# Graph attention and diffusion on one core: leaky slope moved to ScalarE, a last step with its own order, a wait at its use, idle matmuls at both ends

## The chip, the cores and the metric

One core of a Trainium2 chip runs the whole program. The metric is device time in microseconds (us), lower is better. The core has a matrix engine (TensorE, PE in the profile, with its weight loads as PEld), a vector engine (VectorE, DVE), an engine for pointwise functions (ScalarE, ACT), a general one (GpSimd, POOL), and SyncE (SP), which issues transfers. Each engine runs its own queue of instructions in order; engines wait for one another by semaphores. Matrix products land in PSUM banks of 128x512 f32, and everything else lives in SBUF.

## The reference, cut to what matters

There are 16 graphs of 512 nodes with 256 features. Each goes through two layers, each followed by a residual sum and a layer norm.

```python
# layer 0: attention over 8 heads of 64, plus terms from the adjacency
qkv = (x @ W_qkv).reshape(B, N, HEADS, 3, DIM_HEAD)
...
attn = jax.nn.softmax(dots, axis=-1) * LA
attn = attn + LG * adj + LD * jnp.exp(-dist)
out = jnp.einsum('bhij,bhjd->bhid', attn, v)
...
# layer 1: edge weights, row-normalized, applied twice to the features
e = jax.nn.leaky_relu(sj[:, None, :] + si[:, :, None] + ab[0], negative_slope=0.2)
alpha_matrix = A * jnp.exp(e)
transition = alpha_matrix / (jnp.sum(alpha_matrix, axis=-1, keepdims=True) + 1e-12)
for k in range(Wk.shape[0]):
    H = H + Xk @ Wk[k] + bk[k]
    Xk = jnp.einsum('bij,bjd->bid', transition, Xk)
return jax.nn.relu(H)
...
x = _layernorm(x + _L0_gnn_ref(...), axis=-1)
x = _layernorm(x + _L1_gnn_ref(...), axis=-1)
```

## The kernel before, in words

A product of f32 matrices is made as three matmuls of a high and a low part (`split_product`, L465 to L467): high times high, low times high, high times low. Each factor that is made on the chip is therefore split first: ACT writes the high part (L688), DVE subtracts it and writes the low part (L875). A low part is nearly always the last thing that PE waits for.

The program is a row of steps. Step -1 prepares weights and the first query and key, step 0 is layer 0 of graph 0, steps 1 to 15 do layer 0 of one graph and layer 1 of the graph before it side by side, and step 16 is layer 1 of graph 15 alone. Every step has 32 slots, one for each attention unit (512 columns of scores for 128 rows of a head). In a slot every engine does what the unit asks for: PE makes the scores for two units at once (`score_pair`, L584), DVE masks them and finds the row's maximum (L844), ACT takes the exponent and its sum (L747), DVE inverts the sum (L853) and adds the adjacency terms (`add_edges`, L857), PE transposes the result (L594), ACT copies it out (L755), and seven slots later PE multiplies by the values (`weigh`, L617).

Between these, hand-written tables of (slot, job, index) put the other work: `LAYER0_JOBS` and `LAYER1_JOBS` give PE's jobs, `LAYER0_SIDE` and `LAYER1_SIDE` the work without a matmul. `Plan` sorts them, and each engine goes through the same slots. A PE job takes one of three PSUM banks in turn (`RING`) and waits until the job three before it has been read.

Layer 1 of a graph goes: `out_product` (PE) and `mix` (DVE, L920), row statistics (L906), `reciprocal_root` (POOL, L996 and L998), `normalize0` (ACT, L725), `x1_transpose` (PE, L510), `hop0` (PE; DVE reads it at L930 and L931), `source_score` (PE, L554), then the edge weights: `edge_score` adds the two node scores (ACT Identity, L710), `leaky` takes max(x, 0.2 x) (DVE, L914), `alpha_exp` exponentiates (ACT, L714) and multiplies by the adjacency (POOL, L1033), `alpha_split` splits (ACT high, L721; POOL low, L1027). `diffuse2` and `diffuse1` (PE) apply the weights; after `diffuse2` DVE makes `hop` (L937 to L943), and it is split again; after `diffuse1` come the relu, residual and statistics (L948, L954, L958), `normalize1` (ACT, L730), and the store (SP, L419). In step 16 the same tables run without any layer 0 work between them.

At its start POOL waits for the load of `b_out` (`pool.wait_ge(b_out_loaded, 16)`) ahead of everything else that it does, `edge_sum` for graph 0 (L1022) included.

Of the kernel before, what the change touches and what calls it, by code (L numbers as in the profile page):

```python
# [5 lines left out]
P = 128  # L6
# [8 lines left out]
DH = 64  # L15
# [32 lines left out]
    (16, "edge_score", 0), (16, "leaky", 0), (16, "edge_score", 1), (16, "edge_score", 2), (16, "alpha_exp", 0),  # L48
    (16, "leaky", 1), (16, "alpha_exp", 1), (17, "edge_score", 3), (17, "leaky", 2), (17, "leaky", 3),
# [10 lines left out]
SPLITS = ("x_split", "query", "key", "x1_transpose", "hop12", "head_split", "hop1_split")  # L60
SETUPS = ("setup_hop0", "setup_hop12", "setup_out")
WEIGHTS_SLOT = 25
NORM_LAG = 1
RING = 3
X_BIAS_SLOT = 14
SLOTS = range(32)


class Plan:


    def __init__(self, layer0, layer1, following, first=False):
        jobs = ((LAYER0_JOBS if layer0 else []) + (LAYER1_JOBS if layer1 else []) + (NEXT_JOBS if following else []) +
                (FIRST_JOBS if first else []))
        side = ((LAYER0_SIDE if layer0 else []) + (LAYER1_SIDE if layer1 else []) +
                (NEXT_SIDE if following else []) + (FIRST_SIDE if first else []))
# [14 lines left out]
    def follow(self, previous):  # L91

        self.previous = previous
        self.offset = previous.offset + len(previous.jobs) if previous else 0
        self.bank = {j[1:]: (n + self.offset) % RING for n, j in enumerate(self.jobs)}

# [13 lines left out]
LAST = Plan(False, True, False)  # L110
# [38 lines left out]
def graph_layers(nc, x, x_t, adj, adj_t_dram, nodemask, mask_cols, w_qkv, w_out, b_out, w_v_t, b_v, att_w, att_b, w_k, b_k, out):  # L149
# [7 lines left out]
    BUFS = 4  # L157
    assert UNITS == len(SLOTS) and UNITS % BUFS == 0 and NT == 4 and KT == 2 and HT == 4 and HOPS == 3 and N == 512

    ctx = ExitStack()  # L160
    with ctx:
# [96 lines left out]
        turned_bank = [ctx.enter_context(nc.psum_tensor(f"turned_bank{i}", [P, 512], F32)) for i in range(2)]  # L258
        out_bank = ctx.enter_context(nc.psum_tensor("out_bank", [P, 512], F32))
# [5 lines left out]
        def row_tile(u):  # L265
            return u // 2 % NT

        def parts(name, index):
# [8 lines left out]
                "hop1_split": lambda: (hop_hi[:, rows2, 0:D], hop_lo[:, rows2, 0:D]),  # L277
                "head_split": lambda: (head_hi[:, index, :], head_lo[:, index, :]) if index < HT - 1 else
# [10 lines left out]
        def whole(plan, name, index):  # L289
# [3 lines left out]
            if name == "x_split":  # L293
                return x_turned[:, index, :]
            if name == "head_split":
                return out_bank[:, :] if index < HT - 1 else halves(out_bank)
# [39 lines left out]
        leaky_written = layer1_only("leaky_written", NT)  # L336
# [10 lines left out]
        out_written = layer1_only("out_written", 1)  # L347
        out_stored = every("out_stored", 1)
# [17 lines left out]
        constants = sem("constants")  # L366

# [7 lines left out]
        def _(sp):  # L375
# [77 lines left out]
            store_graph(B, B - 1)  # L453
            out_stored.wait(sp, B, 1, 16)
# [3 lines left out]
        def _(pe):  # L458
# [12 lines left out]
            pe.wait_ge(ident_written, 1)  # L471

# [10 lines left out]
            def begin(plan, s, name, index):  # L483

                n = plan.order[name, index] - RING
                if n >= 0:
# [15 lines left out]

            def job(plan, s, name, index):
                done = job_done.sem
                b = begin(plan, s, name, index)
                if name == "x1_transpose":
                    for t in range(NT):
                        if index == 0:
# [27 lines left out]
                elif name == "out_product":  # L536
                    if index == 0:
# [33 lines left out]
                last.then_inc(done, 1)  # L571

# [16 lines left out]
            def turn(s, back, u):  # L589
# [3 lines left out]
                for j in range(NT):  # L593
                    last = nc.tensor.transpose(turned_bank[u % 2][:, tile(j)], probs[:, u % BUFS, tile(j)], ident[:, :])  # L594
                last.then_inc(probs_turned.sem, 1)

            def weigh(s, plan, back, pair, half):
# [12 lines left out]
                turned_written.wait(pe, s, 2 * NT * pair + NT * half + NT, back=back)  # L610
                cols = slice(half * 2 * P, (half + 1) * 2 * P)
                for j in range(NT):
                    for head in range(2):
# [3 lines left out]
                        last = nc.tensor.matmul(out_bank[head * DH:(head + 1) * DH, cols], weights,  # L617
# [458 lines left out]
```

## Time and profile before

| | us |
|---|---|
| median of 3 runs | 1646.32 (1643.53 to 1646.58) |
| the profiled execution | 1640.66 |
| its span | 1638.9 |
| PE busy | 1513.6 (92%) |
| DVE busy | 1382.1 (84%) |
| ACT busy | 1088.0 (66%) |
| POOL busy | 365.4 (22%) |

The span is what the trace covers, from its first to its last instruction; the device time of the same execution is 1.8 us more. Busy shares are means over steps of different kind. A step can be found in the trace by its first instruction on DVE (`column_bias`, L827): step 0 starts at 23.75 us, step 1 at 104.19, step 4 at 300.10, step 14 at 1379.99, step 15 at 1477.02, and the last step's work follows from about 1574.

### The profile page before, as it was taken

The page shows a single profiled execution, that of the slowest core. Times are in us where ns is not written, and L with a number is a line of the kernel's source. Part 1 is how long each engine was busy: PE and PEld are TensorE (multiplying, and loading weights), DVE is VectorE, ACT ScalarE, POOL GpSimd, SP SyncE. Part 2 cuts the span into 40 slices and gives each one's busy share as a digit, 9 for nine tenths or more (in the row PEclk, how much of TensorE's full clock was granted, in tenths as well). Part 3 has the DMA queues.
Part 4 walks back from the last instruction along what each step waited for, and adds up shares of the span by engine and source line. Part 5 has one row for each costly group of instructions (what it writes and reads, how often), then busy time and mean ns, then how long its engine had stood idle before and what let it go on. Part 6 is the DMA issues. An engine that isn't in the chain of part 4 may idle for free.

```text
span 1638.9 us, 29460 instructions
## 1 busy us (share of the span) xinstructions
PE 1513.6 (92%) x10060; PEld 1131.6 (69%) x10060; DVE 1382.1 (84%) x3931; ACT 1088.0 (66%) x2433; POOL 365.4 (22%) x326
## 2 busy tenths in 40 slices
PE   6889999999999999999999999999999999999966
PEld 4557777767776767777767777677777767777755
DVE  5878979798897988979798898988979798897944
ACT  4767667586666767667586666767667577666732
POOL 1012213141131312213141131313113141120302
PEclk9999999999999999999999999999999999999987
DMA  4101010110101102011110102011110110100100
GB/s 143 67 20 54 26 49 27 54 40 27 41 27 54 40 28 59 20 55 27 54 39 27 45 23 67 27 45 43 33 41 27 54 40 27 54 14 27 27 14 13
DMA packets 45156, 65.34 MB, mean 40 GB/s; under 512 B 3536, under 2 KB 23632, under 8 KB 45008
## 3 DMA queue, kind: packets, MB, share of 16 engines
q1 hardware_dynamic: 45008, 63.46, 12.8%
q8 instruction: 82, 1.34, 0.3%
q14 instruction: 66, 0.54, 0.1%
HBM read 55.06 MB, written 8.39 MB: 39 GB/s over the span
## 4 chain that ended last, share of the span: by engine, by line
DVE 37%; issue 34%; PE 24%; ACT 2%; POOL 1%; SPq 1%; DMA 0%; ACTq 0%; DVEq 0%; POOLq 0%
DVE probs L857 8%; PE job_bank L465 5%; PE job_bank L466 5%; PE job_bank L467 5%; PE out_bank L617 4%; DVE x_lo L875 3%; PE score_bank L584 3%; PE turned_bank L594 3%; DVE hop_lo L875 2%; DVE edge L914 2%; DVE row_inv L853 2%; DVE exp_bias L844 2%; DVE hop L943 2%; DVE k_lo L875 2%; DVE y L954 2%
## 5 line engine op out<-in xcount | busy, mean ns | idle before, releaser
L747 ACT ACTIVATE probs<-probs,exp_bias 128x512 f32<-128x512 f32 x512 | 369.8, 722 | 211.2 <-DVE exp_bias L844 211.1
L857 DVE SCALAR_TENSOR_TENSOR probs<-probs,row_inv,edge_row 128x512 f32<-128x512 f32 x512 | 453.2, 885 | 18.2
L844 DVE CUSTOM_DVE_ANT_0 probs<-score_bank,column_bias,row_neg_scale 128x512 f32<-128x512 f32 x512 | 381.7, 746 | 102.2 <-issue 74.1
L755 ACT ACTIVATE turned<-turned_bank 128x512 f32<-128x512 f32 x512 | 303.6, 593 | 181.8 <-PE turned_bank L594 181.8
L594 PE MATMUL turned_bank<-ident,probs 128*128 128x128 f32 x2048 | 297.9, 277 | 35.0 <-DVE probs L857 34.9
L594 PEld LDWEIGHTS turned_bank<-ident,probs 128*128 128x128 f32 x2048 | 236.0, 141 | 94.2 <-DVE probs L857 62.5
L1022 POOL TENSOR_TENSOR edge_row<-edge_row,adj_row 128x512 f32<-128x512 f32 x64 | 83.4, 1304 | 604.5 <-ACT edge_row L702 585.7
L617 PE MATMUL out_bank<-turned,value 128*64 128x256 f32 x1536 | 188.6, 388 | 0.0
L465 PE MATMUL job_bank<-hop_hi,edge_hi 128*128 128x256 f32 (+1 forms) x512 | 153.1, 299 | 18.5 <-DVE hop_lo L875 14.6
L584 PE MATMUL score_bank<-k_hi,q_hi 64*128 64x512 f32 x512 | 128.6, 498 | 35.5 <-DVE k_lo L875 29.8
L467 PE MATMUL job_bank<-hop_hi,edge_lo 128*128 128x256 f32 (+1 forms) x512 | 145.4, 284 | 0.0
L466 PE MATMUL job_bank<-hop_lo,edge_hi 128*128 128x256 f32 (+1 forms) x512 | 145.0, 283 | 0.0
L617 PEld LDWEIGHTS out_bank<-turned,value 128*64 128x64 f32 x1536 | 102.3, 137 | 58.4 <-issue 16.3
L465 PE MATMUL job_bank<-x_hi,wqkv_hi 128*128 128x512 f32 x256 | 118.6, 463 | 16.6 <-DVE wqkv_lo L795 9.4
L465 PEld LDWEIGHTS job_bank<-hop_hi,edge_hi 128*128 128x128 f32 x512 | 97.4, 190 | 44.8 <-issue 27.0
L1033 POOL TENSOR_TENSOR edge<-edge,adj_t 128x512 f32<-128x512 f32 x64 | 88.5, 1393 | 172.4 <-ACT edge L714 172.4
L584 PEld LDWEIGHTS score_bank<-k_hi,q_hi 64*128 64x128 f32 x512 | 48.3, 184 | 110.0 <-issue 62.1
L466 PE MATMUL job_bank<-x_lo,wqkv_hi 128*128 128x512 f32 x256 | 107.0, 418 | 0.0
L467 PE MATMUL job_bank<-x_hi,wqkv_lo 128*128 128x512 f32 x256 | 106.9, 418 | 0.0
L996 POOL TENSOR_TENSOR rstd<-var,neg_half 128x4 f32<-128x4 f32 x32 | 32.5, 1017 | 333.5 <-DVE var L869 333.5
L1027 POOL TENSOR_TENSOR edge_lo<-edge,edge_hi 128x512 fp32r<-128x512 f32 x64 | 96.6, 1519 | 39.6 <-ACT edge_hi L721 39.6
L584 PE MATMUL score_bank<-k_hi,q_lo 64*128 64x512 f32 x512 | 103.4, 398 | 0.0
(125 smaller groups left out, 3144.9 us busy)
## 6 DMA issues: line engine op xcount, KB each, us to landing
adj_row<-in_adj_dram SPq DMA_DIRECT2D x16, 1024.0 KB, 6.4
adj_t<-in_adj_t_dram SPq DMA_DIRECT2D x64, 256.0 KB, 2.7
x_turned<-in_x_t_dram SPq DMA_DIRECT2D x16, 512.0 KB, 4.4
mix<-in_x_dram SPq DMA_DIRECT2D x16, 512.0 KB, 4.0
out_dram<-y SPq DMA_DIRECT2D x16, 512.0 KB, 3.1
adj_t<-in_L_gnn_W_qkv_dram SPq DMA_DIRECT2D x2, 512.0 KB, 5.8
mask_in<-in_nodemask_dram SPq DMA_DIRECT2D x16, 64.0 KB, 3.4
edge<-in_L_gnn_W_qkv_dram SPq DMA_DIRECT2D x1, 512.0 KB, 8.2
```

The costliest lines, as they stand in the source:

```text
L465: nc.tensor.matmul(dst, a_hi, b_hi, start=(n == 0), stop=False)
L466: nc.tensor.matmul(dst, a_hi, b_lo, start=False, stop=False)
L467: last = nc.tensor.matmul(dst, a_lo, b_hi, start=False, stop=(n == len(pairs) - 1))
L584: last = nc.tensor.matmul(score_bank[head][:, :], q[rows, pair % 2, cols], k[rows, pair % 2, :], start=(step == 0), stop=(step == 2))
L594: last = nc.tensor.transpose(turned_bank[u % 2][:, tile(j)], probs[:, u % BUFS, tile(j)], ident[:, :])
L617: last = nc.tensor.matmul(out_bank[head * DH:(head + 1) * DH, cols], weights, turned[:, head, j, cols], start=(j == 0), stop=(j == NT - 1))
L747: nc.scalar.activation(half, half, ACT.Exp, bias=exp_bias[:, u % 2:u % 2 + 1], scale=-1.0, accum_out=row_sum[:, i:i + 1]).then_inc(exp_wri ...
L755: nc.scalar.activation(turned[:, u % 2, :, i * P:(i + 1) * P], turned_bank[u % 2][:, :].rearrange("p (j i) -> p j i", j=NT), ACT.Copy).the ...
L844: nc.vector.tensor_tensor_reduce(out=probs[:, u % BUFS, :], in0=score_bank[u % 2][:, :], in1=column_bias[:, :], scale=row_neg_scale[:, i:i ...
L857: nc.vector.scalar_tensor_tensor(out=probs[:, u % BUFS, :], in0=probs[:, u % BUFS, :], scalar=row_inv[:, i:i + 1], in1=edge_row[:, tile, : ...
L875: nc.vector.tensor_tensor(low, whole(plan, name, index), f32(high), ALU.subtract).then_inc(split_written.sem, 1)
L1027: nc.gpsimd.tensor_tensor(edge_lo[:, index, :], weights, f32(edge_hi[:, index, :]), ALU.subtract).then_inc(edge_split.sem, 1)
```

## The change

- In all layer 1 work the 64 `leaky` operations on DVE go, and `edge_score` on ACT uses Prelu with the slope 0.2 where it used Identity. `alpha_exp` waits for `edge_score` directly.
- The attention rows (`probs`) have 6 buffers where they had 4.
- Step 16 gets tables of its own (`LAST_JOBS`, `LAST_SIDE`) and a ring of six PSUM banks. The last heads' `weigh` writes its second half into another bank, and each half is split by itself (`head_half`), so that `out_product` 0 needs only the first. The statistics of two row tiles stand between the two `mix` additions. `normalize0` and `normalize1` run on ACT for tiles 0 and 2 and on DVE for 1 and 3. The multiplication by the adjacency is on DVE, the low part stays on POOL. `diffuse2` goes through the four edge tiles in the outer loop and the four row tiles in the inner one, and `diffuse1` does edge tiles 0 and 1 for all rows before 2 and 3. Each row tile is stored by a transfer of its own.
- After `out_product` 1 and after `diffuse2` of step 16, PE runs 16 and 8 matmuls whose result nobody reads (`keep_clock`); at the program's start it runs 36 transposes of that kind (`EARLY`).
- POOL's wait for `b_out` moves to its first use, `add_bias` of graph 0.

```diff
@@ tables
-    (16, "edge_score", 0), (16, "leaky", 0), (16, "edge_score", 1), (16, "edge_score", 2), (16, "alpha_exp", 0),
-    (16, "leaky", 1), (16, "alpha_exp", 1), (17, "edge_score", 3), (17, "leaky", 2), (17, "leaky", 3),
+    (16, "edge_score", 0), (16, "edge_score", 1), (16, "edge_score", 2), (16, "alpha_exp", 0),
+    (16, "alpha_exp", 1), (17, "edge_score", 3), 
...
+    (3, "head_half", 0), (6, "head_half", 1), (7, "stats0", 0), (9, "stats0", 1), (9, "moments0", 0),
...
-    BUFS = 4
+    BUFS = 6
...
+        bank += [*score_bank, turned_bank[1]]
@@ tensor engine
             pe.wait_ge(ident_written, 1)
+            for _ in range(EARLY):
+                nc.tensor.transpose(turned_bank[0][:, 0:P], ident[:, :], ident[:, :])
...
+                if name == "diffuse2":
+                    for j in range(NT):
+                        split_ready(plan, s, "hop12", j)
+                        edge_split.wait(pe, s, j + 1)
+                        for i in range(NT):
+                            last = diffuse_pair(banks[i], i, j, width, j == NT - 1)
...
+            def keep_clock(count):
+
+                for _ in range(count):
+                    nc.tensor.matmul(turned_bank[0][:, :], wqkv_hi[:, 0, 0, 0:P], wqkv_hi[:, 0, 0, :], start=True, stop=True)
...
+                if plan.last and (name, index) == ("out_product", 1):
+                    turned_written.wait(pe, s, UNITS, back=1)
+                    keep_clock(AFTER_OUT)
@@ scalar engine
-                    nc.scalar.activation(edge[:, index, :], bank[plan.bank["source_score", 0]][:, :], ACT.Identity,
-                                         bias=node_scores[:, index, 0:1]).then_inc(edge_score_written.sem, 1)
+                    nc.scalar.activation(edge[:, index, :], bank[plan.bank["source_score", 0]][:, :], ACT.Prelu,
+                                         bias=node_scores[:, index, 0:1], alpha=SLOPE).then_inc(edge_score_written.sem, 1)
                 elif name == "alpha_exp":
-                    leaky_written.wait(act, s, index + 1)
+                    edge_score_written.wait(act, s, index + 1)
...
-                    for t in range(NT):
+                    for t in range(0, NT, 2 if plan.last else 1):
@@ vector engine
-                elif name == "leaky":
-                    scores = edge[:, index, :]
-                    edge_score_written.wait(dve, s, index + 1)
-                    nc.vector.scalar_tensor_tensor(out=scores, in0=scores, scalar=SLOPE, in1=scores,
-                                                   op0=ALU.mult, op1=ALU.max).then_inc(leaky_written.sem, 1)
@@ general engine
-            pool.wait_ge(b_out_loaded, 16)
...
+                    if s == 0:
+                        pool.wait_ge(b_out_loaded, 16)
                     x_loaded.wait(pool, s, 1, 16)
```

On DVE, slots 16 and 17 of a two-layer step held two pairs of `leaky` (L914) around one attention row (`row_inv`, `probs`); before:

```order
L875 TENSOR_TENSOR head_lo<-out_bank,head_hi 128x512
L914 SCALAR_TENSOR_TENSOR edge<-edge 128x512 x2
L842 MEMSET wait_carrier 128x1
L844 ISA probs,exp_bias<-score_bank,column_bias,row_neg_scale 128x512
L844 ISA exp_bias 128x1
L853 RECIPROCAL row_inv<-row_sum 128x1
L857 SCALAR_TENSOR_TENSOR probs<-probs,row_inv,edge_row 128x512
L914 SCALAR_TENSOR_TENSOR edge<-edge 128x512 x2
L842 MEMSET wait_carrier 128x1
```

The same place on DVE in the changed program, where the lines are numbered anew:

```order
L985 TENSOR_TENSOR head_lo<-out_bank,head_hi 128x512
L952 MEMSET wait_carrier 128x1
L954 ISA probs,exp_bias<-score_bank,column_bias,row_neg_scale 128x512
L954 ISA exp_bias 128x1
L963 RECIPROCAL row_inv<-row_sum 128x1
L967 SCALAR_TENSOR_TENSOR probs<-probs,row_inv,edge_row 128x512
L952 MEMSET wait_carrier 128x1
```

The four `leaky` are gone, and nothing else on DVE changed its place there; the orders of PE and ACT in steps 1 to 15 are as before.

On PE in the last step, `diffuse2` finished one row tile (one PSUM bank) after the other, with all four edge tiles in each; before, its first bank's end and the second's beginning:

```order
L465 MATMUL job_bank2<-hop_hi,edge_hi 128x258
L466 MATMUL job_bank2<-hop_lo,edge_hi 128x258
L467 MATMUL job_bank2<-hop_hi,edge_lo 128x258
L465 MATMUL job_bank0<-hop_hi,edge_hi 128x258
L466 MATMUL job_bank0<-hop_lo,edge_hi 128x258
```

In the changed program the same job takes each edge tile through four banks, and idle matmuls follow the last one:

```order
L556 MATMUL job_bank2<-hop_hi,edge_hi 128x258
L557 MATMUL job_bank2<-hop_lo,edge_hi 128x258
L558 MATMUL job_bank2<-hop_hi,edge_lo 128x258
L556 MATMUL score_bank0<-hop_hi,edge_hi 128x258
L557 MATMUL score_bank0<-hop_lo,edge_hi 128x258
L558 MATMUL score_bank0<-hop_hi,edge_lo 128x258
L556 MATMUL score_bank1<-hop_hi,edge_hi 128x258
L557 MATMUL score_bank1<-hop_lo,edge_hi 128x258
L558 MATMUL score_bank1<-hop_hi,edge_lo 128x258
L586 MATMUL turned_bank0<-wqkv_hi 128x512 x8
L556 MATMUL turned_bank1<-hop_hi,edge_hi 128x256
```

Only 12 of its 48 matmuls now need the last edge tile, where before all four banks did and three of them were untouched until the first was done.

## Rows read from the trace of the kernel before

**Rows 1.** The page: span, busy time of each engine, and the chain's shares by engine.

```profile
span 1638.9 us, 29460 instructions
...
PE 1513.6 (92%) x10060; PEld 1131.6 (69%) x10060; DVE 1382.1 (84%) x3931; ACT 1088.0 (66%) x2433; POOL 365.4 (22%) x326
...
DVE 37%; issue 34%; PE 24%; ACT 2%; POOL 1%; SPq 1%; DMA 0%; ACTq 0%; DVEq 0%; POOLq 0%
```

**Rows 2.** Windows, eleven steps: us, PE, PEld, DVE, ACT, POOL busy, clock, DMA.

```profile
300.10:1379.99 1079.89, 1027.36 (x6913) 770.95 (x6912) 945.06 (x2685) 741.75 (x1661) 251.13 (x220) 0.99 0.13 39
```

**Rows 3.** Instructions by line over the whole span: count, busy us, mean ns, idle.

```profile
L914 DVE SCALAR_TENSOR_TENSOR edge<-edge 128x512 f32<-128x512 f32 x64 | 49.3, 811 | 2.4 <-ACT edge L710 2.4
...
L688 ACT ACT_TABLE_LOAD x1 | 1.3, 1283 | 0.8 <-PEq L1058 0.8
```

**Rows 4.** Waits in the eleven steps of rows 2: us, times, longest.

```profile
PE score_bank L584 <- DVE k_lo L875: 19.7, 11, 1.8
...
PE job_bank L465 <- DVE hop_lo L875: 15.5, 22, 0.9
...
PE turned_bank L594 <- DVE probs L857: 14.1, 48, 0.4
```

**Rows 5.** Timeline of DVE in step 14: start, us, what, idle before.

```profile
1429.80 0.17 DVE L853 RECIPROCAL row_inv<-row_sum 128x1 f32<-128x1 f32 x1 [0.72 <-ACT probs L747]
1430.00 1.62 DVE L857 SCALAR_TENSOR_TENSOR probs<-probs,row_inv,edge_row 128x512 f32<-128x512 f32 x1
...
1436.45 0.75 DVE L857 SCALAR_TENSOR_TENSOR probs<-probs,row_inv,edge_row 128x512 f32<-128x512 f32 x1
1437.47 0.75 DVE L844 CUSTOM_DVE_ANT_0 probs<-score_bank,column_bias,row_neg_scale 128x512 f32<-128x512 f32 x1 [0.27 <-issue]
```

**Rows 6.** Timeline of POOL at the same place.

```profile
1428.54 2.53 POOL L1033 TENSOR_TENSOR edge<-edge,adj_t 128x512 f32<-128x512 f32 x2 [9.30 <-ACT edge L714]
```

**Rows 7.** Timeline of PE at the same place.

```profile
1434.43 0.50 PE L465 MATMUL job_bank<-x_hi,wqkv_hi 128*128 128x512 f32 x1 [0.49 <-DVE hop_lo L875]
...
1437.04 0.39 PE L584 MATMUL score_bank<-k_hi,q_lo 64*128 64x512 f32 x2
```

**Rows 8.** Windows of 2 us behind the start of steps 13 and 14, as rows 2.

```profile
1281.71:1283.71 2.00, 2.00 (x6) 1.54 (x5) 1.89 (x8) 1.84 (x5) 0.00 (x0) 0.50 0.48 173
...
1379.99:1381.99 2.00, 2.00 (x12) 1.59 (x11) 1.89 (x8) 1.84 (x5) 0.00 (x0) 1.00 0.48 172
```

**Rows 9.** Timeline of the start: POOL, DVE and PE.

```profile
20.11 2.51 POOL L1022 TENSOR_TENSOR edge_row<-edge_row,adj_row 128x512 f32<-128x512 f32 x2 [18.76 <-DMA b_out_all<-in_L_gnn_b_out_dram]
...
21.42 2.42 DVE L887 SCALAR_TENSOR_TENSOR edge_row<-edge_row,mask_col,mask_in 128x512 f32<-128x512 f32 x2 [3.81 <-POOL edge_row L1022]
...
25.91 0.50 PE L584 MATMUL score_bank<-k_hi,q_hi 64*128 64x512 f32 x2 [2.42 <-DVE exp_bias L844]
```

**Rows 10.** Timeline of the last step, up to `normalize0`.

```profile
1582.07 0.36 PE L465 MATMUL job_bank<-wout_hi,head_hi 128*128 128x256 f32 x1 [1.52 <-DVE hop_lo L875]
...
1588.62 1.40 DVE L906 BATCH_NORM_STATS2 stats<-mix 128x6 f32<-128x256 f32 x4
...
1592.11 2.07 ACT L725 ACTIVATE x<-mix,shift,rstd 128x256 f32<-128x256 f32 x4 [10.91 <-POOL shift L998]
```

**Rows 11.** Window from the first `x1_transpose` to `source_score`, as rows 2.

```profile
1592.86:1602.54 9.68, 8.32 (x32) 6.78 (x33) 3.35 (x10) 2.52 (x5) 0.00 (x0) 0.52 0.01 3
```

**Rows 12.** Timeline of the last step, from the edge weights to the last rows.

```profile
1605.64 4.27 POOL L1033 TENSOR_TENSOR edge<-edge,adj_t 128x512 f32<-128x512 f32 x3 [13.56 <-ACT edge L714]
...
1613.55 2.50 POOL L1027 TENSOR_TENSOR edge_lo<-edge,edge_hi 128x512 fp32r<-128x512 f32 x2
...
1616.19 0.56 PE L465 MATMUL job_bank<-hop_hi,edge_hi 128*128 128x258 f32 x1 [0.25 <-POOL edge_lo L1027]
...
1624.14 0.36 PE L465 MATMUL job_bank<-hop_hi,edge_hi 128*128 128x256 f32 x1 [1.66 <-DVE hop_lo L875]
...
1630.11 0.48 DVE L948 SCALAR_TENSOR_TENSOR y<-job_bank,alpha_inv,y 128x256 f32<-128x256 f32 x1
```

More of the change, by code:

```diff
@@ L452, in _ @@
                     store_graph(s, s - 1)
-            store_graph(B, B - 1)
-            out_stored.wait(sp, B, 1, 16)
+            rows = out[bass.ds(B - 1, 1)].rearrange("b (t p) d -> p (b t) d", p=P)
+            for t in range(NT):
+                sp.wait_ge(last_rows[t], 1)
+                sp.dma_start(rows[:, t, :], y[:, t, :]).then_inc(last_stored, 16)
+            sp.wait_ge(last_stored, 16 * NT)
+            out_stored.wait(sp, B, 0, 16)
         @block.tensor
@@ L483, in begin @@
             def begin(plan, s, name, index):
-                n = plan.order[name, index] - RING
-                if n >= 0:
+                n = plan.order[name, index] - plan.ring
+                if plan.last and n < 0:
+                    if n == -LAST_RING:
+                        for j in plan.previous.jobs[-RING:]:
+                            signal, back, count = bank_read(plan.previous, *j[1:])
+                            if signal is split_written:
+                                signal.wait(pe, s, count - len(plan.previous.split))
+                            else:
+                                signal.wait(pe, s, count, back=1 + back)
+                        exp_bias_written.wait(pe, s, UNITS, back=1)
+                    elif n == -1:
+                        turned_written.wait(pe, s, UNITS, back=1)
+                elif n >= 0:
                     signal, back, count = bank_read(plan, *plan.jobs[n][1:])
@@ L610, in weigh @@
                 turned_written.wait(pe, s, 2 * NT * pair + NT * half + NT, back=back)
+                if plan.last and half == 1:
+                    exp_bias_written.wait(pe, s, UNITS, back=1)
                 cols = slice(half * 2 * P, (half + 1) * 2 * P)
@@ L629, in step @@
                         job(plan, s, name, index)
[L630 to L631 removed]
+                    if plan.unit(slot, TURN_LAG):
+                        turn(s, *plan.unit(slot, TURN_LAG))
             step(-1, BEFORE)
@@ L890, in job @@
                         op0=ALU.mult, op1=ALU.mult).then_inc(edge_written.sem, 1)
+                elif name == "normalize0":
+                    if plan.last:
+                        for t in (1, 3):
+                            normalize_rows(s, x1, mix, rstd0, shift0, shift0_written, t).then_inc(x1_last, 1)
+                elif name == "normalize1":
+                    if plan.last:
+                        for t in (1, 3):
+                            normalize_rows(s, y, y, rstd1, shift1, shift1_written, t).then_inc(last_rows[t], 1)
+                elif name == "alpha_exp":
+                    if plan.last:
+                        weights = edge[:, index, :]
+                        alpha_exp_written.wait(dve, s, index + 1)
+                        adj_loaded[index].wait(dve, s, 1, 16, back=1)
+                        nc.vector.tensor_tensor(weights, weights, adj_t[:, index, :], ALU.mult
+                                                ).then_inc(alpha_written.sem, 1)
                 elif name == "att_product":
@@ L1028, in step @@
                                                     ).then_inc(edge_split.sem, 1)
-                        elif name == "alpha_exp":
+                        elif name == "alpha_exp" and not plan.last:
                             weights = edge[:, index, :]
```

116 lines of the change are left out of this document (91 added, 25 removed), and 5 rows, old and new, of the table LAST_JOBS.

## The prediction

> **What bounds the kernel now.** I read the page first [rows 1]. PE is busy 92% and DVE 84% of the span, yet the chain that ended last lies on DVE for 37% and on PE for 24%. Neither share says what an edit is worth, so the next view is a window over eleven of the fifteen two-layer steps [rows 2]: 1079.89 us, or 98.2 a step, with PE busy 93.4 and DVE 85.9 a step. PE therefore has only 52.5 us of holes in eleven steps, 4.8 a step. No edit that leaves PE's work and clock as they are can gain more than that in such a step. The waits of the same stretch say where the holes are [rows 4]: 19.7 us once a step for `k_lo`, 15.5 us twice a step for `hop_lo`, 14.1 us for the attention rows ahead of their transposes. That is 4.5 us a step, nearly all of it. Steps 1 to 15 are thus PE work with a few holes that DVE makes. At the start and in the last step it is otherwise: there the engines wait for one another in turn, and a saved microsecond on the path is a saved microsecond of span [rows 9 to 12].
>
> **Steady steps: the slope moves.** The 64 `leaky` cost DVE 49.3 us [rows 3], four a step, 3.1 us. What does ACT pay? Prelu stands nowhere in the trace; the nearest row is Identity on the same line and tile, and ACT is free for 30% of these steps [rows 2], so I take the same price. If Prelu were to cost half a `leaky` (0.4 us) more, that would be 1.6 us a step on an engine with 30 us to spare.
>
> What of DVE's 3.1 us reaches the end of the step? I follow it through step 14. The first pair gives little: the next attention row already waits 0.72 us for its exponent on ACT [rows 5], and that exponent stands behind three `edge_score` and two `alpha_exp` that come no earlier than the scores do. What comes sooner is the end of ACT's wait for the first `leaky`, about 0.5 us. The second pair gives more on DVE, but it runs into PE: the mask of the next pair of units at 1437.47 waited 0.27 us already [rows 5], and its scores end on PE at 1437.43 [rows 7]. PE comes to them sooner only by the one hole ahead of them, the 0.49 us for `hop_lo` at 1434.43 [rows 7]. So DVE has its time back and idles. Behind that, part of the later holes closes, the second `hop_lo` wait (at most 0.9) and the transposes' waits (0.3 to 0.4 each) [rows 4].
>
> Against it stands POOL. The addition of the adjacency terms took 1.62 us at 1430.00 and 0.75 at 1436.45, the same instruction on the same shape [rows 5]; the long one ends 0.55 us behind a POOL multiplication that ran from 1428.54 to 1431.07 [rows 6]. POOL's multiplications and low parts hang on `alpha_exp`, so they come sooner and meet the same additions sooner: the collisions move and do not go. The Trainium skill says the same in "SBUF — State Buffer", section "Who interferes with whom": a DVE instruction with both inputs in SBUF contends with a GpSimd instruction that reads SBUF, through a shared port held as an exclusive lock. By that rule the removed `leaky`, whose two inputs are both in SBUF, would also have been victims, so that removing them would remove collisions; the row agrees on the lock, and if the collisions went with them the term would be about -27, not -12.
>
> The `k_lo` hole stays: it follows the step's last key product, whose split is behind that product and not behind slot 17. So of 4.5 us of holes, 1.8 can't go, and 2.7 is the most; the least is the 0.3 us of a mask's wait. I take 0.8, the 0.49 hole and a third of the 0.93 one, near the lower end, because PE is continuous between them. Over 15 steps that is **-12 us** (bounds -5 and -40).
>
> Six buffers for four: -0. The masks' waits in rows 5 fall together with the end of the score pair on PE, not with a buffer's release.
>
> **The start.** POOL's first `edge_sum` waited till 20.11 for `b_out`, and DVE's `edge_mask` behind it for 3.81 us [rows 9]. With the wait at its use, PE's idle 2.42 us ahead of the second score pair goes. At most DVE's whole 3.81 goes; at least 0.5, if the sums now collide with DVE's own additions in this stretch. I add 0.6 to the 2.42 because PE after a hole runs at its lower level for a while (the window behind one such hole shows a granted clock of 0.50, that without it 1.00 [rows 8]) and this hole closes: **-3** (bounds -0.5 and -5). The 36 transposes run while the weights load, ahead of PE's first product; should they run past it, the query product is late and the adjacency's exponent on ACT covers it. Price 0, at worst +1.
>
> **The last step.** By its parts:
> - `head_half`: the 1.52 us that `out_product` waited for the low part goes, as the first half is split under the second half's `weigh` [rows 10]: -1.5.
> - Statistics between the two `mix`: half of 1.40 [rows 10]: -0.7.
> - `normalize0` on two engines: 2.07 becomes 1.0 or so [rows 10], on the path for 0.9. From there to `source_score` PE was busy 8.32 us at a granted clock of 0.52, the 1.2 GHz level [rows 11]. With 16 idle matmuls ahead, at 2.4 GHz, that work takes 4.3. As transposes are paced by the rows' arrival I count 2.8 of the 4.0: together -3.7 (bounds -0.9 if the clock stays low, -4.9).
> - The edge weights: POOL worked from 1605.64 to 1616.05 without a break, of which three multiplications took 4.27 [rows 12]. All four, 5.7 us, move to DVE, which was idle there. But ACT must still give score, exponent and high part of each tile, so POOL now waits for ACT: -2.1 (bounds 0 and -5.7).
> - `diffuse2` behind the last low part: from 1616.19 to 1622.48 (1624.14 less the wait of 1.66 [rows 12]), 6.3 us. Now 12 matmuls remain. At 8.32/32 = 0.26 us each at the low level [rows 11], 0.13 at the high one, that is 1.6: -4.5 (at the low level -3.2).
> - Then all four rows reach DVE at once instead of one by one, so the last hop is split later: +0.6.
> - `diffuse1`: from 1624.14 to the last row's relu at 1630.11 [rows 12], 6.0 us. Its first row is now complete after 30 matmuls, where it was after 12; 18 x 0.13 = 2.3 later, less 0.5 as it starts on half the split; DVE's rows queue behind it: +1.8.
> - `normalize1` on two engines would give 1 us like `normalize0`, but four transfers are issued one after another by SP: -0.4.
>
> Sum **-10.5** (bounds -5 and -15).
>
> **Sum.** -12 - 3 - 10.5 = -25.5. The profiled execution took 1640.66, so the changed one should take 1615.2, a ratio of 0.9845. The runs' median is 1646.32, 0.35% above the profiled execution; the ratio gives **1620.8**. About 0.2%, 3.3 us, is what a measurement of this kernel can tell from no change.
>
> **The rivals.**
> - A, DVE is the bound, as the chain's 37% suggests: the whole 3.1 us returns, 46 us in place of 12. Against it: PE's holes allow 2.7. It would need the clock's share too. 1587; 6%.
> - B, the clock: if the holes at the steps' ends shrink, PE keeps its higher level. A step's start at 0.50 instead of 1.00 over 2 us costs about 1 us [rows 8], 1.2 with its tail; over some 12 steps that is 14 more. For it: one step's start stands at 1.00 already [rows 8]. Against it: the `k_lo` wait is 1.8 in all eleven [rows 4]. 1607; 14%.
> - C, PE alone bounds the steps: 0.1 a step, start and end as above. 1640.66 - 15 = 1625.7, or 1631 by the median; 17%.
> - D, slower: POOL's operations, half a microsecond to a microsecond sooner, each fall on an addition in the steady steps which they missed before. A collision costs 0.9 [rows 5]. It decides from 25.5/15 = 1.7 us a step on, two more collisions. With three, 2.7, the time is 1615.2 + 40 = 1655, by the median 1661. For it: POOL has 20 operations a step [rows 2]. Against it: the removed `leaky` leave DVE idle in the same slots. 5%.
> - E, Prelu and the exponent need different tables on ACT: a load is 1.28 us [rows 3], four a step around the two groups of scores are 5.1 us on ACT, of which some 3.7 would stand ahead of an exponent that DVE waits for: 1615.2 + 55 = 1670, by the median 1676. "ScalarE: Activation LUTs" in the Trainium skill, section "Table sets: the hidden batching unit", tells to batch by set for that reason; it does not list Prelu. The changed program's order holds a single load, as before, so 2%.
>
> My forecast, 1614 to 1628 of its own, has 56%. Faster by over 0.2% are it, A, B and C, save a fringe of C: 0.91. Within 0.2%: 0.03. Slower: D and E with a little more: 0.06. The range from 1601 to 1636 leaves out A, D, E and the far half of B.
>
> **What would show it.** Steps 1 to 14 take 97.4 instead of 98.2, with the `hop_lo` waits down to half and the `k_lo` wait still 1.8; DVE's share falls by three points and its idle time goes to `issue` or PE. `column_bias` starts at about 21 instead of 23.75. The last step's window from the first x1 transpose to `source_score` shows a granted clock near 1.00 and some 6 us. I am wrong if the two-layer steps change by more than 2 us either way, or if the last step keeps its 0.52.

## The result and the profile after

The changed kernel takes 1595.51 us (median of 4 runs, 1593.12 to 1597.32), where the kernel before took 1644.92 beside it: a ratio of 0.9704, 95% interval 0.9678 to 0.9730. That is 49 us faster. I had forecast 26, and the measured time lies below the range.

The page of the changed kernel, as [rows 1]:

```profile
span 1595.6 us, 29525 instructions
...
PE 1502.8 (94%) x10120; PEld 1132.2 (71%) x10120; DVE 1326.5 (83%) x3876; ACT 1080.4 (68%) x2430; POOL 358.6 (22%) x322
...
PE 35%; DVE 33%; issue 29%; DMA 1%; ACT 1%; POOL 0%; SPq 0%; ACTq 0%; DVEq 0%; POOLq 0%
```

The span is 43.3 us shorter. PE and DVE have changed places at the head of the chain, which says that the steps shifted from one bound towards the other and not how much it gave. For that I cut both spans at the same instructions: `column_bias` at each step's start, and ACT's copy of the last unit's attention row. (300.10 us, called the start of step 4 ahead of the prediction, is that of step 3; the eleven steps of [rows 2] are steps 3 to 13.)

| stretch | before | after | difference |
|---|---|---|---|
| start and step 0 (to step 1's `column_bias`) | 104.19 | 102.88 | -1.3 |
| steps 1 to 14, 14 x 98.06 and 14 x 95.96 | 1372.83 | 1343.49 | -29.3 |
| step 15, to the last copy | 98.60 | 95.88 | -2.7 |
| last step | 63.28 | 53.35 | -9.9 |

So in this pair of executions the start gave 1.7 us less than forecast, the last step nearly what was forecast, and the two-layer steps 32 in place of 12. Two windows of the kernel before and two of the changed one, a whole step each (columns as [rows 2]); the first of each pair starts at a clock of 1.00, the second at 0.50:

```profile
987.92:1084.84 96.92, 92.25 (x627) 69.06 (x626) 85.71 (x245) 67.36 (x152) 22.90 (x20) 0.99 0.12 40
889.60:987.92 98.32, 93.67 (x631) 70.45 (x630) 85.78 (x246) 67.46 (x152) 22.91 (x20) 0.99 0.13 39
```

```profile
1063.86:1159.05 95.19, 91.75 (x630) 69.37 (x629) 81.87 (x241) 66.97 (x152) 22.72 (x20) 1.00 0.13 40
966.87:1063.86 96.99, 93.23 (x632) 70.55 (x631) 82.38 (x242) 67.19 (x152) 22.77 (x20) 0.99 0.13 40
```

DVE is 3.4 to 3.8 us less busy in a step, and the step is 1.3 to 1.7 shorter at either clock. The first 2 us of the last two steps shown, as [rows 8]:

```profile
1063.86:1065.86 2.00, 2.00 (x12) 1.59 (x11) 1.89 (x8) 1.85 (x5) 0.00 (x0) 1.00 0.48 172
966.87:968.87 2.00, 2.00 (x6) 1.58 (x5) 1.89 (x8) 1.85 (x5) 0.00 (x0) 0.50 0.48 173
```

Call a start low when the granted clock over these 2 us is below 0.9. Before, 10 of the 14 steps had a low start, at 0.50 to 0.59; after, 6 did, at 0.50 to 0.69. Steps that start at 1.00 take 97.0 on the mean before and 95.4 after, the others 98.5 and 96.8. The fastest steps after, 95.2 us, are what the expectations below call the quiet step. So 1.7 us a step is work and waits, 0.4 the mix of the two kinds.

Where in the step is the 1.7? The masks (L844, now L954) of slots 17, 18, 20 and 21, in step 14 before (1379.99) and in step 12 after (1159.05), DVE's timeline:

```profile
1428.33 0.74 DVE L844 CUSTOM_DVE_ANT_0 probs<-score_bank,column_bias,row_neg_scale 128x512 f32<-128x512 f32 x1
1433.30 0.74 DVE L844 CUSTOM_DVE_ANT_0 probs<-score_bank,column_bias,row_neg_scale 128x512 f32<-128x512 f32 x1
...
1439.26 1.85 DVE L857 SCALAR_TENSOR_TENSOR probs<-probs,row_inv,edge_row 128x512 f32<-128x512 f32 x1
1442.72 0.74 DVE L844 CUSTOM_DVE_ANT_0 probs<-score_bank,column_bias,row_neg_scale 128x512 f32<-128x512 f32 x1
```

```profile
1206.12 0.75 DVE L954 CUSTOM_DVE_ANT_0 probs<-score_bank,column_bias,row_neg_scale 128x512 f32<-128x512 f32 x1
...
1208.14 0.17 DVE L963 RECIPROCAL row_inv<-row_sum 128x1 f32<-128x1 f32 x1 [1.26 <-ACT probs L857]
...
1209.96 0.74 DVE L954 CUSTOM_DVE_ANT_0 probs<-score_bank,column_bias,row_neg_scale 128x512 f32<-128x512 f32 x1
...
1215.72 0.75 DVE L954 CUSTOM_DVE_ANT_0 probs<-score_bank,column_bias,row_neg_scale 128x512 f32<-128x512 f32 x1 [1.73 <-PE turned_bank L695]
...
1217.52 0.82 DVE L967 SCALAR_TENSOR_TENSOR probs<-probs,row_inv,edge_row 128x512 f32<-128x512 f32 x1
...
1219.96 0.74 DVE L954 CUSTOM_DVE_ANT_0 probs<-score_bank,column_bias,row_neg_scale 128x512 f32<-128x512 f32 x1
```

From the step's start the four masks stand at 48.3, 53.3, 57.5 [rows 5] and 62.7 us before, and at 47.1, 50.9, 56.7 and 60.9 after. DVE is 2.4 us early in slot 18, then waits 1.73 for PE's score pair, and 0.8 is left in slot 20: the forecast to its first decimal. (The row names the transposes as what ended the wait; the score pair behind them ends later, at 1215.69, just ahead of the mask.)

```profile
1215.30 0.39 PE L685 MATMUL score_bank<-k_hi,q_lo 64*128 64x512 f32 x2
```

But one instruction later the gain is 1.8 again. The addition of slot 20 took 1.85 us before and takes 0.82 now. POOL's timeline at that place, before and after:

```profile
1439.26 1.30 POOL L1027 TENSOR_TENSOR edge_lo<-edge,edge_hi 128x512 fp32r<-128x512 f32 x1 [0.92 <-ACT edge_hi L721]
```

```profile
1216.50 1.29 POOL L1154 TENSOR_TENSOR edge_lo<-edge,edge_hi 128x512 fp32r<-128x512 f32 x1 [1.37 <-ACT edge_hi L828]
```

POOL's low part started with the addition before; now it is 1.0 us ahead of it and ends at 1217.79, just as the addition gets going. I had the collisions move and not go. This one went. It is the only one: of the six additions a step that took over 1 us (the medians of slots 4, 17, 20, 21, 27 and 30), the other five still do, that of slot 17 1.70 where it took 1.62.

### The profile page after: what moved, and what is told of

It is laid out like the page before. It is cut to its first block, busy times and chain, and to the rows that moved or that the text cites. A ratio compares the mean times of both kernels' runs of the same rounds, so it can differ in the third digit from the quotient of the medians.

```text
span 1595.6 us, 29525 instructions
## 1 busy us (share of the span) xinstructions
PE 1502.8 (94%) x10120; PEld 1132.2 (71%) x10120; DVE 1326.5 (83%) x3876; ACT 1080.4 (68%) x2430; POOL 358.6 (22%) x322
## 4 chain that ended last, share of the span: by engine, by line
PE 35%; DVE 33%; issue 29%; DMA 1%; ACT 1%; POOL 0%; SPq 0%; ACTq 0%; DVEq 0%; POOLq 0%
PE job_bank L502 7%; DVE probs L967 6%; PE job_bank L503 6%; PE job_bank L504 6%; PE out_bank L721 6%; PE turned_bank L695 5%; PE score_bank L685 5%; DVE x_lo L985 3%; DVE hop L1063 2%; DVE k_lo L985 2%; DVE hop_lo L985 2%; DVE row_inv L963 2%; DVE q_lo L985 2%; DVE y L1074 2%; DVE stats L1078 2%
## 5 line engine op out<-in xcount | busy, mean ns | idle before, releaser
L954 DVE CUSTOM_DVE_ANT_0 probs<-score_bank,column_bias,row_neg_scale 128x512 f32<-128x512 f32 x512 | 381.7, 746 | 118.9 <-issue 66.8
L967 DVE SCALAR_TENSOR_TENSOR probs<-probs,row_inv,edge_row 128x512 f32<-128x512 f32 x512 | 438.3, 856 | 18.2
L502 PE MATMUL job_bank<-hop_hi,edge_hi 128*128 128x258 f32 (+1 forms) x480 | 142.4, 297 | 6.7 <-DVE hop_lo L985 6.7
L721 PEld LDWEIGHTS out_bank<-turned,value 128*64 128x64 f32 x1536 | 102.7, 138 | 59.2 <-issue 17.8
L504 PE MATMUL job_bank<-hop_hi,edge_lo 128*128 128x258 f32 (+1 forms) x480 | 135.5, 282 | 0.0
L503 PE MATMUL job_bank<-hop_lo,edge_hi 128*128 128x258 f32 (+1 forms) x480 | 135.0, 281 | 0.0
L502 PE MATMUL job_bank<-x_hi,wqkv_hi 128*128 128x512 f32 x256 | 114.3, 446 | 2.8 <-DVE wqkv_lo L905 2.8
L502 PEld LDWEIGHTS job_bank<-hop_hi,edge_hi 128*128 128x128 f32 x480 | 90.7, 189 | 31.8 <-issue 22.0
L503 PE MATMUL job_bank<-x_lo,wqkv_hi 128*128 128x512 f32 x256 | 103.8, 405 | 0.0
L685 PE MATMUL score_bank<-k_lo,q_hi 64*128 64x512 f32 x512 | 102.9, 396 | 0.0
```

The costliest lines, as they stand in the source:

```text
L502: nc.tensor.matmul(dst, a_hi, b_hi, start=(n == 0), stop=False)
L503: nc.tensor.matmul(dst, a_hi, b_lo, start=False, stop=False)
L504: last = nc.tensor.matmul(dst, a_lo, b_hi, start=False, stop=(n == len(pairs) - 1))
L685: last = nc.tensor.matmul(score_bank[head][:, :], q[rows, pair % 2, cols], k[rows, pair % 2, :], start=(step == 0), stop=(step == 2))
L721: last = nc.tensor.matmul(dst[head * DH:(head + 1) * DH, cols], weights, turned[:, head, j, cols], start=(j == 0), stop=(j == NT - 1))
L954: nc.vector.tensor_tensor_reduce(out=unit_probs(s, u), in0=score_bank[u % 2][:, :], in1=column_bias[:, :], scale=row_neg_scale[:, i:i + 1] ...
```

## The experiments

Twelve kernels ran. Each is given by its ratio to the kernel before on the same chip, with the 95% interval, or by its median; the changed kernel's ratio is 0.9704 (0.9678 to 0.9730). Step times, clocks and waits are those of one profiled execution of each kernel.

**The slope alone** (r1), on the kernel before, the edit cut to what matters:

```diff
-... ACT.Identity, bias=node_scores[:, index, 0:1])
+... ACT.Prelu, bias=node_scores[:, index, 0:1], alpha=SLOPE)
-                    leaky_written.wait(act, s, index + 1)
+                    edge_score_written.wait(act, s, index + 1)
```

> The kernel before with the slope on ScalarE alone. Theory (the steady steps gave the surplus: PE's holes in slots 16 to 24 close by 1.3 us a step, one DVE-POOL collision goes, the clock dips a little less often): -2.0 a step, 28 to 33 us below before, about 1615, all of it between step 1 and step 15. Rival 1 (my forecast of 0.8 a step was right and the surplus came from the six buffers or the new start): -12, about 1633. Rival 2 (all of DVE's time counts): -46, about 1599.

Measured: 1607.49, ratio 0.9776 (0.9756 to 0.9797), 37 us below before. More than the theory, less than rival 2. Its steps 1 to 14 are 95.51 on the mean, and 13 of them start at 1.00; those 13 take 95.4, as in the changed kernel. The slope makes three quarters of the whole gain, and nothing of it hangs on the buffers or the start. Prelu costs as Identity does: 691 ns in the changed kernel against 683.

**One pair of `leaky` back** (r2 and r3), with Identity for its tiles; the table entries and `alpha_exp`'s wait come back with them:

```diff
...
+                    if index in (0, 1) and not plan.last:   # (2, 3) in the second kernel
+                        ... ACT.Identity ...
...
```

> The changed kernel with Identity and leaky again for edge tiles 0 and 1 of steps 1 to 15. Theory (DVE waits behind the first pair for its exponent anyway, and PE's score pair stops it at slot 20): 0 to 0.6 us a step, 0 to +9 on the changed kernel. Rival (DVE's time counts as such, each pair alike): +1.0 a step, +15.

> The changed kernel with Identity and leaky again for edge tiles 2 and 3 of steps 1 to 15. Theory (the second pair stands ahead of the low part that PE waits for, and delays POOL so that the collision of slot 20 is back): +1.2 to +1.8 us a step, +18 to +27 on the changed kernel, and the addition of slot 20 takes 1.8 us again. Rival (each pair alike): +1.0 a step, +15.

Measured: 1607.01 (0.9772) with the first pair, 12 above the changed kernel; 1615.28 (0.9823) with the second, 20 above. The pairs are not alike. The first cost a little more than my theory allowed, though, and its rows say why. DVE and POOL in slot 20 of the kernel with the first pair back:

```profile
739.65 0.75 DVE L962 CUSTOM_DVE_ANT_0 probs<-score_bank,column_bias,row_neg_scale 128x512 f32<-128x512 f32 x1 [1.08 <-PE turned_bank L696]
...
741.45 1.48 DVE L975 SCALAR_TENSOR_TENSOR probs<-probs,row_inv,edge_row 128x512 f32<-128x512 f32 x1
```

```profile
741.09 1.29 POOL L1167 TENSOR_TENSOR edge_lo<-edge,edge_hi 128x512 fp32r<-128x512 f32 x1 [1.36 <-ACT edge_hi L836]
```

The mask of slot 20 stands where it stood without the pair (56.64 us from the step's start against 56.67), since PE holds it back in both. The pair's 1.2 us on DVE is absorbed there. But POOL's low part comes 0.6 later, meets the addition, which takes 1.48 in place of 0.82, and every mask behind it is 0.61 to 0.62 late to the end of the step. With the second pair back, the collision that I had named returned in 11 of the 14 steps, where the addition of slot 20 takes 1.84 to 1.86. In the other three POOL's low part comes a little earlier and meets the addition of slot 19 (1.87 to 1.89; that of slot 20 then takes 1.03). Step 10, which starts at 980.80:

```profile
1039.40 1.84 DVE L975 SCALAR_TENSOR_TENSOR probs<-probs,row_inv,edge_row 128x512 f32<-128x512 f32 x1
1039.41 1.30 POOL L1167 TENSOR_TENSOR edge_lo<-edge,edge_hi 128x512 fp32r<-128x512 f32 x1 [0.89 <-ACT edge_hi L836]
```

The mask of slot 20 is at 56.81 from the step's start, 0.14 late, and that of slot 21 at 62.06, 1.15 late: the fastest step is 96.3 where it was 95.2. So by these rows the collision is 1.0 of the second pair's 1.15 us. The rest of the pair's time on DVE is absorbed ahead of slot 20, as with the first pair.

**The collision moved, nothing else.** First an attempt in the changed kernel (r7), by putting the split of tile 1 behind the exponent of tile 3:

```diff
-    (20, "alpha_split", 1), (20, "alpha_exp", 3),
+    (20, "alpha_exp", 3), (20, "alpha_split", 1),
```

> The changed kernel with the split of edge tile 1 behind the exponent of tile 3 in slot 20, on ScalarE and GpSimd alike; nothing else moves. Theory (the collision of slot 20 with POOL is worth 1 us of every step, and only its timing decides): the addition of slot 20 takes over 1.5 us again, the quiet step 95.9 to 96.3 in place of 95.2, +10 to +16 us. Rival (PE alone bounds the step, collisions are hidden): the same within 3 us.

Measured: 1593.50, 0.9669 (0.9649 to 0.9689), not slower. It says nothing on the collision, because there was none: POOL's multiplication for tile 3 took the low part's place (it starts 1.0 us ahead of the addition, as the low part did), and the addition took 0.83. Then the other way, in the kernel with the first pair back, where the collision was (r10):

```diff
-    (18, "alpha_exp", 2), (19, "alpha_split", 0), (20, "alpha_split", 1), (20, "alpha_exp", 3),
+    (18, "alpha_exp", 2), (19, "alpha_split", 0), (19, "alpha_split", 1), (20, "alpha_exp", 3),
```

> r2_first_pair with the split of edge tile 1 in slot 19, right behind that of tile 0, so that POOL's low part ends before DVE's addition of slot 20 begins. Theory (the 0.6 us a step that the first pair cost is that one collision, carried to the step's end): the addition of slot 20 back to 0.75 us, the quiet step 95.2 where r2 had 95.85, -9 against r2_first_pair's 1607. Rival (the first pair's own 1.1 us of DVE is what counts): 95.85 still.

Measured: 1592.75, 0.9682 (0.9650 to 0.9714), 14 below the 1607 that it should lower by 9; the two ran at different times on different chips, and its profile has fewer low starts (4 for 6). DVE and POOL at the same place:

```profile
926.34 0.75 DVE L962 CUSTOM_DVE_ANT_0 probs<-score_bank,column_bias,row_neg_scale 128x512 f32<-128x512 f32 x1 [1.08 <-PE turned_bank L696]
...
928.13 0.75 DVE L975 SCALAR_TENSOR_TENSOR probs<-probs,row_inv,edge_row 128x512 f32<-128x512 f32 x1
```

```profile
925.03 2.63 POOL L1167 TENSOR_TENSOR edge_lo<-edge,edge_hi 128x512 fp32r<-128x512 f32 x2 [0.78 <-ACT edge_hi L836]
928.29 1.75 POOL L1173 TENSOR_TENSOR edge<-edge,adj_t 128x512 f32<-128x512 f32 x1 [0.64 <-ACT edge L829]
```

The two low parts are done by 927.66, the addition takes 0.75, and the steps that start at 1.00 take 95.1 to 95.7 where they took 95.8 to 96.4, with all of the pair's `leaky` still on DVE. It is the collision and not DVE's time that the first pair cost. That the earlier split is a gain by itself was not tried in the changed kernel; against it, this kernel's fastest step, 95.1, is no faster than the changed kernel's. How the collision reaches the step's end shows on PE, in its waits for `hop_lo`, over eleven steps each: the changed kernel, the first pair back, and the same with the split moved.

```profile
PE job_bank L502 <- DVE hop_lo L985: 5.2, 11, 0.5
PE job_bank L503 <- DVE hop_lo L993: 10.2, 11, 0.9
PE job_bank L503 <- DVE hop_lo L993: 4.3, 11, 0.4
```

**The clock** (r9). Seven idle matmuls in the wait for `k_lo` (the hole) ahead of each step's first score pair:

```diff
+                if u == 0 and plan.layer1:
+                    exp_bias_written.wait(pe, s, u)
+                    for _ in range(7):
+                        nc.tensor.matmul(score_bank[0][:, :], wqkv_hi[:, 0, 0, 0:P], wqkv_hi[:, 0, 0, :], start=True, stop=True)
```

> The changed kernel with 7 idle matmuls of 128x512 in the k_lo hole of every two-layer step. Theory (the clock drops at step starts come from that hole and cost 1.3 us each): no start of a step below 0.9, every step 95.2: 5 such starts in the profile of the changed kernel and some slower ones beside, -7 to -12. Rival (the clock drops have another cause): the same, or +2 where the idle matmuls run past the hole.

Measured: 1604.76, 0.9742 (0.9724 to 0.9759): slower than the changed kernel by 9 by the medians, by 6 by the ratios. Half of the theory stands: all 15 two-layer steps start at a clock of 1.00, and none of the eleven kernels that keep the hole as it was has that, though four of them have a single low start. The other half fell to how I filled it; PE's timeline ahead of such a step:

```profile
1350.70 1.89 PE L680 MATMUL score_bank<-wqkv_hi 128*128 128x512 f32 x7 [1.19 <-DVE exp_bias L958]
1352.53 0.50 PE L689 MATMUL score_bank<-k_hi,q_hi 64*128 64x512 f32 x2
```

The idle matmuls had to wait 1.19 us for their bank, so they began when the hole was two thirds over and put the score pair 1.3 us behind `k_lo` (ready at 1351.26). The steps became 96.1 to 96.7.

**Useful work in the hole** (r8), the query product that follows the score pair anyway:

```diff
+                    early = plan.slots[slot][:1] if plan.layer0 and plan.layer1 and slot == 0 else []
+                    for name, index in early:
+                        job(plan, s, name, index)
                     if plan.layer0 and slot % 2 == 0:
                         score_pair(s, plan, slot)
-                    for name, index in plan.slots[slot]:
+                    for name, index in plan.slots[slot][len(early):]:
```

> The changed kernel with the step's first query product ahead of its first score pair on PE, so that it runs while PE waits for k_lo. Theory (the k_lo hole of 1.8 us is the largest that is left, and PE bounds the step): 1.3 to 1.8 us a step, and the clock drops that follow the hole go as well: -25 to -35, about 1565. Rival (DVE, idle only 13 us a step, or the masks of slots 0 to 2 set the step's start): -5 or less.

Measured: 1590.25, 0.9650 (0.9633 to 0.9668): the rival was right about the step, the theory about the clock. Waits of PE from 300 to 1300 us, with ten holes, changed kernel and this one:

```profile
PE score_bank L685 <- DVE k_lo L985: 17.9, 10, 1.8
PE turned_bank L695 <- DVE probs L967: 10.9, 36, 0.4
```

```profile
PE turned_bank L695 <- DVE probs L970: 25.3, 48, 1.4
...
PE score_bank L685 <- DVE k_lo L988: 3.9, 10, 0.4
```

The 14 us that the one wait lost, the other gained: PE comes early to the next transposes and waits there for the attention row. The shortest steps are 95.2 as before. What is left of the gain is the clock: all 15 starts at 1.00. How much time that is worth these runs do not settle: r7, r12 and r4, which keep the hole and have the changed kernel's fastest steps and 2, 1 and 3 low starts of 15, have ratios of 0.9669, 0.9670 and 0.9708, and the first two can't be told from this one.

**Is it DVE that holds the step's turn?** (r11) On top of that, one of the two `edge_mask` of slot 31 goes to slot 1 of the next step, where DVE idles:

```diff
-    (30, "edge_exp", 1), (31, "edge_mask", 0), (31, "edge_mask", 1)]
+    (30, "edge_exp", 1), (31, "edge_mask", 0)]
...
+    (1, "edge_mask", 1),
...
-                    g = s if index >= NT // 2 else s + 1
+                    g = s if index >= 1 else s + 1
```

> r8_query_first with one of the two edge_mask operations moved from DVE's slot 31 to slot 1 of the next step, where DVE idles ahead of the masks of slot 2. Theory (from slot 29 to slot 1 DVE is the path, which is why r8's filled hole came back as a wait of 1.4 us for the attention rows): -0.6 to -0.7 us a step, the quiet step 94.5, 9 us below r8, about 1580. Rival (ScalarE or PE set the step's turn as well): 95.2 still, the same as r8.

Measured: 1584.39, 0.9627 (0.9589 to 0.9665), 6 us below r8 where 9 were expected; the intervals of the two overlap, so the profile has to tell. The window of a whole step:

```profile
1148.13:1242.80 94.67, 91.73 (x630) 69.21 (x629) 82.21 (x242) 66.87 (x152) 22.32 (x20) 1.00 0.14 41
```

Its steps are 94.5 to 95.3, 0.5 shorter on the mean (94.96 against 95.49), and no other kernel has a step below 95.0. Its last step is 1.8 us longer than r8's (55.2 from the last copy on, for 53.45), and the cause of that is open. DVE is the path at the step's turn. This version beats both kernels.

**The rest of the change**, each part taken back in the changed kernel (r4, r5, r12, r6):

> The changed kernel without the 36 transposes at PE's start. Theory (PE waits for k_lo at 19.3 us whatever its clock was before): the same within 1 us, column_bias at 20.5. Rival (the idle transposes let PE's first products come sooner and the step after profit): +1.5 to +3.

Measured: 1595.38, 0.9708 (0.9692 to 0.9724): the same. `column_bias` starts at 20.45 with and without.

> The changed kernel with POOL's wait for b_out at its start again. Theory (only PE's idle ahead of the second score pair goes, most of the 3.3 us at column_bias is lost again within step 0): column_bias back at 23.7, the whole +1 to +2 on the changed kernel. Rival (my forecast of the start): +3.

Measured: 1601.08, 0.9714 (0.9689 to 0.9739). `column_bias` is at 25.4, where I expected 23.7: POOL's first sum could start at 21.77, when `b_out` had landed, where it started at 20.11 in the profile before. Step 1 is at 106.4, 2 to 6 later than in the kernels with the moved wait; by the ratios the two can't be told apart.

> The changed kernel with four buffers for the attention rows again. Theory (the masks wait for the score pair on PE, not for a buffer): the same within the measurement. Rival (buffers are part of the surplus): +5 to +10.

Measured: 1589.92, 0.9670 (0.9635 to 0.9704): no loss.

> The changed kernel without the 16 and 8 idle matmuls of the last step. Theory (they hold the clock through the waits there): the window from the first x1 transpose to source_score falls to a clock near 0.5 and takes 2.5 to 3 us more, diffuse1 up to 2 us more: +3 to +5 in the profile's last step, 0.2 to 0.3%. Rival (the shorter waits of the new order hold the clock by themselves): the same within 1 us.

Measured: 1596.85, 0.9707 (0.9671 to 0.9743), which alone shows nothing; the last step does. From the last copy to the end it takes 57.1 against 53.35. Its window from the x1 transposes to `source_score`, and the same of the changed kernel (columns as [rows 11], which answers to them):

```profile
1553.58:1562.45 8.87, 7.64 (x32) 6.72 (x33) 3.35 (x10) 1.54 (x3) 0.00 (x0) 0.55 0.00 0
```

```profile
1557.70:1564.11 6.41, 4.70 (x33) 3.87 (x33) 3.34 (x11) 1.53 (x3) 0.00 (x0) 1.00 0.00 0
```

The idle matmuls are worth 3.7 us, 2.5 of them here.

## Why the prediction was wrong, point by point

- **Steady steps: -12 forecast, -32 in the profile, -37 by the runs of the slope alone. This is the term that failed**, and in it the step "the collisions move and do not go". The frame held: at equal clock 1.7 us a step came back, of the 2.7 that PE's holes allowed, and rival A's 3.1 is out. The `k_lo` wait is still 1.8, the `hop_lo` waits fell from 15.5 us to 5.2 over eleven steps, and the mask of slot 20 came 0.8 us sooner, held by PE as worked out. But I let the gain end there. The low part's collision with the addition one instruction on, 1.0 us a step or 15 in all, was visible in the trace (1439.26 on both engines), and POOL's low part moved by more (1.8 us) than DVE's addition did (0.8), because ACT no longer waits for `leaky` while DVE still waits for PE. That is two engines' shifts to compare, and I compared none. The other 0.4 a step, 6 us, is the clock (next point). The prediction named -27 for the case that collisions went with the `leaky`; with it the sum gives about 1606, still 10 above what was measured. The Trainium skill's rule in "SBUF — State Buffer", section "Who interferes with whom", that a DVE instruction with two SBUF inputs contends with a GpSimd instruction that reads SBUF, is borne out by the kernel with tile 1's split moved: 1.48 us with the overlap and 0.75 without. The second pair of `leaky` was a victim too: beside POOL it takes 0.95 us on the mean when it is back, the first pair 0.68.
- **The clock: rival B at 14%.** I tied it to the hole's size and gave it little since the hole stays. The hole did stay, and the low starts fell all the same, from 11 of 15 to 6 in the changed kernel's profile and to 1 in that of the slope alone. None is left in the three kernels that fill or shorten the hole (45 starts), and each of the eleven others has 1 to 11 of 15, so they go with it; but why the same 1.8 us is followed by a low clock in one step and not in the next is open. The two windows of [rows 8] both stand behind a `k_lo` wait of 1.8, so they do not show a clock with and without a hole, as the prediction read them. A low start was priced at 1 to 1.2 us and cost 1.4 (98.5 less 97.0). Five to ten fewer are 7 to 14 us, which is probably why the medians differ by more than the profiled pair does.
- **The start: -3 forecast, -1.3 in the profiled pair, about -2.8 over all profiles.** The three profiles with the wait at POOL's start reach step 1 at 104.2, 106.0 and 106.4 us, the eleven with the moved wait at 100.4 to 104.1, 102.7 on the mean; the one that I compared with was the earliest of the three. So this term was about right, and the lower bound that I named is part of it: with POOL's sums at 15.05, DVE's two `bk_sum` additions met them.

```profile
15.49 1.11 DVE L911 TENSOR_TENSOR bk_sum<-mix 128x256 f32<-128x256 f32 x1 [1.79 <-DMA mix<-in_L_gnn_bk_dram]
16.64 1.37 DVE L913 TENSOR_TENSOR bk_sum<-bk_sum,mix 128x256 f32<-128x256 f32 x1
```

They took 0.42 and 0.43 before, so `k_lo` and the first score pair came 1.6 later; the second pair still came 0.9 sooner (24.99 for 25.91 [rows 9]), and step 1's start differs by up to 4 us among kernels with the same start, later where step 0 had more time at a granted clock of 0.50 (9 to 16 us of it).
- **The last step: -10.5 forecast, -9.9.** By its parts, from the last copy on: to `normalize0` -1.7 (forecast -2.2), from there to `source_score` -3.4 (-3.7), to the last low part -2.4 (-2.1), to `diffuse1` -3.2 (-3.9), to the last relu +1.8 (+1.8), to the end -1.1 (-0.4). No part is off by more than 0.7, so the sum is no luck, though 6.3 less 1.6 for `diffuse2` is 4.7 and not the 4.5 that was put there. Four rows that answer to [rows 10 to 12]:

```profile
1557.05 1.09 ACT L832 ACTIVATE x<-mix,shift,rstd 128x256 f32<-128x256 f32 x2 [9.04 <-POOL shift L1123]
...
1572.55 2.66 POOL L1154 TENSOR_TENSOR edge_lo<-edge,edge_hi 128x512 fp32r<-128x512 f32 x2 [0.29 <-ACT edge_hi L828]
1580.13 0.36 PE L556 MATMUL turned_bank<-hop_hi,edge_hi 128*128 128x256 f32 x1 [1.10 <-DVE hop_lo L985]
1587.89 0.47 DVE L1068 SCALAR_TENSOR_TENSOR y<-job_bank,alpha_inv,y 128x256 f32<-128x256 f32 x1
```

- **Six buffers, 36 transposes: nothing that the runs show**, as priced. Rivals C, D and E are out: the steps gave 2.1 us each, and Prelu brought no second table load and its price is that of Identity.

## What to carry to other kernels

When an instruction leaves one engine, shift every engine by its own amount and look again at each overlap of a slow instruction with one on another engine that slows it; here a single overlap that went was worth 1.0 of the 1.7 us a step. Where two engines take turns as the bound, closing a wait on one shows up as a wait on the other: cost the next wait before counting the first. A PE wait that another wait would replace anyway can still be followed by a low clock (1.4 us a step here); work moved into it removed the low starts, and idle work there must not wait for a bank.

## What the runs showed of the hardware

- The same addition of two 128x512 SBUF tiles takes 0.75 us alone and 1.48 to 1.89 in the collisions above, beside a POOL operation on the same shape. With the first pair back 0.66 us of such a loss came out as 0.62 at the step's end.
- A run of transposes raised PE's pace at the program's start. With the 36 transposes the first six 128x512 products are 0.23 us apart, without them 0.43; the second and third product of each:

```profile
9.11 0.40 PE L503 MATMUL job_bank<-x_lo,wqkv_hi 128*128 128x512 f32 x1
9.34 0.40 PE L504 MATMUL job_bank<-x_hi,wqkv_lo 128*128 128x512 f32 x1
```

```profile
9.51 0.63 PE L503 MATMUL job_bank<-x_lo,wqkv_hi 128*128 128x512 f32 x1
9.94 0.63 PE L504 MATMUL job_bank<-x_hi,wqkv_lo 128*128 128x512 f32 x1
```

- The clock column reads 1.00 in that stretch for both. The trace without the transposes holds no record of the clock before 23.2 us, and the column shows 1.00 where there is none; there the spacing of the products has to tell.
- A wait of 1.8 us on PE is followed by a low start of the step (0.50 to 0.70 over 2 us) in 1 to 11 of 15 steps, depending on the kernel and the execution. In r8 and r11, where that wait was 0.4 us and the longest later one 1.4 and 0.9, none of 30 steps had one.
